# Projection of a four-layer block: order of x parts, last inversions, two spread banks and the query loads

## The diff under test

ScalarE and VectorE split the next chunk's x at the start of a step and no longer behind its product copies and norms. The two inversions of the last chunk stand one step earlier on VectorE, behind that step's norms and ahead of its low parts; the last null norms follow the second of them; ScalarE copies the first inversion behind the product copy. The last two spreads go to two product banks and wait for no earlier spread. The first query loads are issued behind the 24th store and no longer behind the 16th.

```diff
+        def spread_bank(r):
+
+            late = r - (r_number(SPLIT, KEY) + FRONT + 2)
+            return rps[r % 2] if late < 0 else mps[1 + late]
...
-                    if q == 2 * NPAIR - 1:
+                    if q == (SPLIT if normed else 2) * NPAIR - 1:
                         for first_of in (0, NPAIR):
                             eng.wait_ge(s[f"store{first_of % NST}"], 16 * (first_of // NST + 1))
                         for g in range(2):
...
-                    if r >= 2:
+                    if 2 <= r < r_number(SPLIT, KEY) + FRONT + 2:
                         eng.wait_ge(s["used"], r - 1)
                     which = NPAIR if i == KEY else pair(q)
-                    eng.matmul(rps[r % 2][:], t["ebc"][:, which, :], inv_hl[:, (c + back) % 2, :], start=True, stop=True
+                    eng.matmul(spread_bank(r)[:], t["ebc"][:, which, :], inv_hl[:, (c + back) % 2, :], start=True, stop=True
                                ).then_inc(s["r"], 1)
...
-                    if normed and inverted(g, 14) is not None:
+                    if normed and inverted(g, 14) is not None and inverted(g, 14) != SPLIT:
                         inverse_copy(inverted(g, 14))
+                    if normed and chunk(g, 9) is not None and chunk(g, 9) + 1 < NCH:
+                        x_high(chunk(g, 9) + 1)
                     if g <= N:
                         c, i, q = item(g - 1)
...
-                    if chunk(g, 9) is not None and chunk(g, 9) + 1 < NCH:
+                    if not normed and chunk(g, 9) is not None and chunk(g, 9) + 1 < NCH:
                         x_high(chunk(g, 9) + 1)
+                    if normed and inverted(g, 14) == SPLIT:
+                        inverse_copy(SPLIT)
...
-                    eng.tensor_tensor(qn[:, q % NQN, :], qs[:, q % NQS, :], rps[r % 2][:], ALU.mult).then_inc(s["used"], 1)
+                    eng.tensor_tensor(qn[:, q % NQN, :], qs[:, q % NQS, :], spread_bank(r)[:], ALU.mult).then_inc(s["used"], 1)
...
-                    if normed and inverted(g, 13) is not None:
+                    if normed and inverted(g, 13) is not None and inverted(g, 13) < SPLIT:
                         inverse(inverted(g, 13))
+                    if chunk(g, 9) is not None and chunk(g, 9) + 1 < NCH:
+                        x_low(chunk(g, 9) + 1)
                     for c, i in due(g, R_AT + 1) if normed else ():
...
-                    if chunk(g, 9) is not None and chunk(g, 9) + 1 < NCH:
-                        x_low(chunk(g, 9) + 1)
+                    if normed and inverted(g, 12) in (SPLIT, SPLIT + 1):
+                        inverse(inverted(g, 12))
+                    if normed and inverted(g, 12) == SPLIT + 1:
+                        null_norms(SPLIT)
...
-                    if normed and chunk(g, 16) is not None:
+                    if normed and chunk(g, 16) is not None and chunk(g, 16) != SPLIT:
                         null_norms(chunk(g, 16))
```

## What the kernel has to compute

```python
xn = ln(x, g_norm)
q = (xn @ Wq).reshape(b, n, HEADS, DIM_HEAD).transpose(0, 2, 1, 3)   # 16 heads of 64
kv = xn @ Wkv
k, v = (kv[..., :DIM_HEAD], kv[..., DIM_HEAD:])
...
q = l2norm(q) * q_scale
k = l2norm(k) * k_scale
```

## Where the time went without the edit

| what | value |
|---|---|
| time, median of 3 (lowest to highest) | 2155.71 us (2154.24 to 2156.84) |
| profiled execution: its own time, span | 2156.53 us, 2154.7 us |
| TensorE, VectorE, ScalarE, GpSimd busy | 91%, 77%, 62%, 48% |
| 300.67 to 323.70 (one chunk, layer 1): TensorE, VectorE, ScalarE busy, clock, DMA | 21.57, 17.11, 17.03 us, 1.00, 174 GB/s |
| 346.50 to 364.60 (behind the last product) | 7.88, 14.67, 8.88 us, 0.73, 324 GB/s |
| 364.60 to 372.00 (to the attention's first results) | 1.75, 0.02, 1.28 us, 0.50, 248 GB/s |

### One profiled run, no edit

How to read it: one execution, slowest core, us unless ns; L and a number is a source line. 1 busy time by engine, 2 the same in 40 slices (tenths; PEclk the granted TensorE clock), 3 DMA queues, 4 the chain that set the end, 5 groups by cost and what they waited for, 6 DMA issues and landing times. The chain is left out here.

```text
span 2154.7 us, 39274 instructions
## 1 busy us (share of the span) xinstructions
PE 1954.6 (91%) x12122; PEld 1437.5 (67%) x12122; DVE 1655.3 (77%) x4090; ACT 1344.7 (62%) x2922; POOL 1043.9 (48%) x1310
## 2 busy tenths in 40 slices
PE   6998596999999999589999999985796999999988
PEld 5887464766666668466666666675564666666668
DVE  5877866888888877658888788858467888888857
ACT  2223565777777765247777777744575777777753
POOL 1443123666766653206667556623024666766633
PEclk9999697999999999799999999997897999999999
DMA  5630168333333343477888888840465433333333
GB/s 146 195 121 20 48 213 278 108 118 118 118 118 118 118 152 110 143 274 209 250 257 245 246 248 250 269 155 21 137 225 193 133 118 118 118 118 118 118 118 118
DMA packets 248074, 339.38 MB, mean 158 GB/s; under 512 B 28694, under 2 KB 154780, under 8 KB 247868
## 3 DMA queue, kind: packets, MB, share of 16 engines
q1 hardware_dynamic: 247868, 336.86, 50.3%
HBM read 250.62 MB, written 102.91 MB: 164 GB/s over the span
## 5 line engine op out<-in xcount | busy, mean ns | idle before, releaser
L1722 POOL TENSOR_SCALAR at_row<-at_row,at_inv 128x769 f32<-128x769 f32 (+7 forms) x384 | 696.0, 1813 | 413.3 <-DVE at_inv L1878 411.8
L1921 ACT ACTIVATE at_row<-at_row,at_nmax 128x769 f32<-128x769 f32 (+7 forms) x768 | 594.5, 774 | 217.6 <-DVE at_nmax L1895 210.2
L1895 DVE CUSTOM_DVE_ANT_0 at_row<-at_s,bias,at_row 128x768 f32<-128x768 f32 (+7 forms) x768 | 614.4, 810 | 56.0 <-PE at_s L1826 35.4
L1838 PE MATMUL at_t<-ident,at_row 128*128 128x128 f32 x3456 | 530.6, 281 | 2.3 <-ACT at_pt L1916 1.5
L1838 PEld LDWEIGHTS at_t<-ident,at_row 128*128 128x128 f32 x3456 | 390.4, 142 | 206.1 <-issue 112.3
L1825 PE MATMUL at_s<-k_hh,q_hl 128*128 128x512 f32 (+3 forms) x1152 | 461.5, 401 | 33.7 <-SPq L1786 23.0
L1853 PE MATMUL at_o<-at_pt,v 128*64 128x256 f32 (+3 forms) x2688 | 454.8, 454 | 1.7 <-DVE at_pt L1733 1.7
L1826 PE MATMUL at_s<-k_lp,q_h 65*128 65x512 f32 (+3 forms) x1152 | 393.3, 353 | 0.0
L1916 ACT ACTIVATE at_pt<-at_t 128x512 f32<-128x512 f32 (+2 forms) x576 | 308.8, 536 | 117.1 <-PE at_t L1838 114.9
L1733 DVE COPY at_pt<-at_t 128x384 f32<-128x384 f32 (+3 forms) x576 | 281.0, 488 | 115.3 <-PE at_t L1838 114.3
L1853 PEld LDWEIGHTS at_o<-at_pt,v 128*64 128x64 f32 x2688 | 160.7, 136 | 161.2 <-issue 96.2
(11 more groups left out here) (256 smaller groups left out, 2807.4 us busy)
## 6 DMA issues: line engine op xcount, KB each, us to landing
q_dram<-o_in SPq DMA_DIRECT2D x76, 512.0 KB, 3.9
bias<-bands_dram SPq DMA_DIRECT2D x64, 512.0 KB, 5.9
q_hl<-q_dram SPq DMA_DIRECT2D x96, 256.0 KB, 4.2
q_hl<-q_dram SPq DMA_DIRECT2D x192, 128.0 KB, 3.1
bands_dram<-brow_dram SPq DMA_DIRECT2D x2, 8192.0 KB, 32.1
bias<-corners_dram SPq DMA_DIRECT2D x256, 64.0 KB, 4.8
bias<-in_fside SPq DMA_DIRECT2D x32, 448.0 KB, 4.2
q_h<-q_dram SPq DMA_DIRECT2D x48, 256.0 KB, 5.0
```

What stands on the lines that cost most here:

```text
L1722: return eng.tensor_scalar(cells(u), cells(u), inv[:, u % RING:u % RING + 1], None, ALU.mult)
L1838: last = eng.transpose(t_ps[m % NTR][:, c * P:(c + 1) * P], weights(u)[:, here:here + P], t["ident"][:])
L1895: eng.tensor_tensor_reduce(out=weights(u), in0=s_ps[u % 2][:, 0:width], in1=bt[:, lo:lo + width], scale=-1.0, scalar=null_cell(u)[:, 0:1], ...
L1921: eng.activation(cells(u), cells(u), ACT.Exp, scale=-1.0, bias=nmax[:, i:i + 1], accum_out=rsum[:, i:i + 1]).then_inc(s["exp"], 1)
```

## On the chip

New time over old: 0.9959, so close to no change.

| what | before | after |
|---|---|---|
| time, median of 7 runs each on the same chips (lowest to highest) | 2158.11 us (2154.24 to 2161.97) | 2147.83 us (2145.46 to 2158.51) |
| ratio, with 95% interval | | 0.9959 [0.9941, 0.9978] |
| profiled execution: its own time, span | 2156.53 us, 2154.7 us | 2158.51 us, 2156.7 us |

The change makes the kernel 8.8 us faster by the ratio (4.7 to 12.7 us). The profiled execution of after was the slowest of its seven. It lost its time outside the changed code: from the attention's first matmul of layer 1 to the projection's first product of layer 3 it took 1171.98 us, the traces of all other kernels here 1161.8 to 1165.4 us; the excess lies behind the start of layer 2's attention (575.2 us from there, against 567.1 to 570.3 us). So traces are compared by projection, from its first product to the attention's first matmul.

The account below looks back on a forecast made before the run. TensorE was taken to bound the projection of layers 1 and 3, busy 21.6 of 23.0 us. The sum, 2 x (4.5 + 1.5) = 12 us, led from 2155.7 to 2143.7 us, 8 times in 10 between 2138 and 2150.

Parts of the forecast that it names:

- The boundaries: Between chunks of the projection, x parts put first start some 2 us earlier and end TensorE's wait: 4.5 us per layer.
- the product copy behind the high parts: On ScalarE at a chunk boundary: hardly delayed by high parts put first, as ScalarE idles there.
- The tail: From the last product to the attention's first matmul: about 2.3 us to gain, of which 1.5 us per layer was counted.
- the key's low part: In the tail: it leaves the place ahead of the last inversion, 0.68 us.
- the wait for a spread bank: In the tail, behind the last product: this wait of 0.35 us goes.
- the null norms: In the tail: 0.5 us of them leaves the place ahead of the last low parts.
- The query loads: Nine loads, 1.5 MB, just ahead of the last eight stores: they count against the tail, leaving 1.5 of 2.3 us.
- The milder form: At the layer's end, loads push the last stores back 4.9 us per layer while the boundaries still gain: near 2156 us.
- A shorter wait for a slot: In the tail: the 1.3 us slot wait shortens, which may give a little more.

## Review

### Why the prediction was right in its direction, and which term of its sum failed

The main cause of the measured gain (0.9959, 8.8 us) is that TensorE no longer waits for the next x's parts: the last chunk's key comes 4.9 us earlier in each of the two layers. With the x parts moved alone the kernel took 0.9951 of its time (0.9933 to 0.9970), as much as the whole change gains; the other moves together added nothing that the times show. What they gained up to the last norm was lost again at the end of the layer, because the nine query loads now stand ahead of the last eight stores: 4.0 us in layer 1 and 4.3 us in layer 3.

Point by point:

- The boundaries: TensorE was seen to wait 1.5 us at each, parts put first were to start some 2 us earlier, and this was to give 4.5 us per layer. Right: 4.9 us by the trace. A chunk took 23.03 us before and 21.28 after, with TensorE busy in all of it. That the product copy behind the high parts would hardly be late was right too.
- The tail: the key's low part, the wait for a spread bank, the null norms and some smaller things were to give about 2.3 us. The size was right: at the end of the last norm the change is 7.6 us ahead in layer 1, of which 4.9 us came from the boundaries, so 2.7 us from the tail (3.3 us in layer 3). But it depends on there being no wait for a slot on the way: with the query loads put back behind the 16th store, where they had stood, the last norm ended 3.9 us later, and with the inversions and banks moved alone the stretch from the last key to the last norm was 0.1 us longer in layer 1 and 1.1 us shorter in layer 3. What each term gave was not separated.
- The query loads: they were to leave 1.5 of the 2.3 us. This is the step that failed, a term that was mis-sized: the loads were given 0.8 us, and their new place costs 4.0 and 4.3 us. That price was measured with the bias loads issued two stores earlier in both kernels: with the query loads ahead of the last stores 2147.96 us, with them behind the 16th store 2139.49 us, 8.5 us less, and 108.7 us from the projection's first product to the attention against 104.7 in layer 1, with the last norm at the same place. Instead of 1.5 us gained the change loses some 1.5 us per layer between the last key and the attention (43.0 us before, 44.4 and 44.8 after).
- The milder form that the prediction named against itself, 4.9 us per layer from 1.5 MB at 324 GB/s, had nearly the right size, but its end near 2156 us counted no gain behind the boundaries, and there were 2.7 us of it.
- A shorter wait for a slot (1.3 us before, ScalarE's copy of the 23rd pair of heads waiting for the 17th store to land) was to give a little. Its absence gave more than that, and at a place where it was not looked for. With the x parts moved alone, and the loads in their old place behind the 16th store, this wait grows from 1.3 to 2.7 us (layer 1). So putting the loads back, with the rest of the change kept, gains nothing (0.9960): each place has its own wait.

So the tail was forecast with the wrong sign, and the time fell within the stated range only because the boundaries make up most of the sum and the range is wide. By the traces the two projections gave 6.6 us: 9.8 from the boundaries, where 9 were forecast, less 3.2 in the tails, where 3 more were forecast. The timed interval, 4.7 to 12.7 us, excludes neither this nor the forecast 12 us.

What the new wait is made of: SyncE issues the nine loads from 345.41 to 352.24 us, so the 25th store is issued some 4.5 us later than with the loads behind the 16th store and the bias loads early (94.1 against 89.6 us behind the first product). It also lands 5.6 us behind its issue and not 2.7. A ScalarE copy then waits 4.0 us and the next 0.6 us for slots, the last low parts come later, and the landing of the last store takes 4.6 us of SyncE's waiting and no longer 2.8. So SyncE's issuing and the bytes ahead both delay the 25th store; how they share in the 4.0 us at the attention was not separated. At the old place the bytes ahead are what counts: with 2 MB of bias loads 14 us earlier, and nothing else touched, the 17th store was issued at the same time, landed in 2.8 us and not 8.5, and the wait of 2.5 us went. The page "DMA: Bandwidth & Descriptors" of the Trainium skill, section on queues, rings and completion order, says that each DMA engine consumes the descriptors of a ring in order; the traces agree, by the same 8.5 and 2.8 us.

Two things stay open. The inversions alone gave 0.9984 by time, but in the traces between 0.6 us less and 1.3 us more per layer. And the projections of the change give 6.6 us by the traces, the times 8.8 us; the stretch from layer 1's attention to layer 3's projection, in which the change alters nothing, took from 1161.8 to 1165.4 us in seven traces and 1172.0 in the eighth, enough to hide the rest.

### What to carry to other kernels

Before transfers are moved within a queue, look at what stands behind them and when its landing is needed: here 1.5 MB that nobody yet wanted delayed stores whose slots were waited for, and the attentions by 4.0 and 4.3 us. If both places of a transfer are full, move a third one into the lull: the bias loads, issued 14 us earlier where the DMA engines had been 42% busy (300 to 311 us, with the query loads put back), opened the old place and made the rest of the change worth 0.9917 of the time and not 0.9960. And where a placement costs nothing and gains nothing, look for two waits that replace each other before calling the placement neutral.

### What the runs showed of the hardware

A 512 KB store takes 3.4 to 4.2 us to land where the queue is open and 8.5 to 9.3 us at 318 to 345 us behind other traffic, in kernels that differ in nothing but the time at which four loads were issued. The median over the whole span (3.9 us before, 4.5 us after) hides this. One and the same store, the 17th, issued at the same time in both, took 2.8 us in one and 8.5 us in the other.

A small VectorE instruction can take five times its length while GpSimd works. The 128x80 subtraction of two SBUF tiles that ends an inversion took 0.24 us at 309.33 us before, with GpSimd idle, and 1.24 us in the tail, from 347.98 to 349.22 us after, while GpSimd ran two subtractions from 346.61 to 349.13 us. Over all eight kernels traced here it runs 80 times: 68 times with GpSimd idle, in 0.24 to 0.25 us, and 12 times beside a subtraction of GpSimd's, in 1.21 to 1.25 us. At layer 1's end in the kernel with the x parts moved alone, GpSimd had just finished, and the same subtraction took 0.24 us:

```profile
349.65 2.95 POOL L1612 TENSOR_TENSOR o_in<-wo_raw,o_in 128x512 fp32r<-128x512 f32 x2 [1.90 <-ACT o_in L1365]
352.70 0.24 DVE L1541 TENSOR_TENSOR bias<-pj_inv,bias 128x80 fp32r<-128x80 f32 x1
```

After the change, where it had not:

```profile
346.61 2.52 POOL L1623 TENSOR_TENSOR o_in<-wo_raw,o_in 128x512 fp32r<-128x512 f32 x2 [1.68 <-ACT o_in L1370]
347.98 1.24 DVE L1548 TENSOR_TENSOR bias<-pj_inv,bias 128x80 fp32r<-128x80 f32 x1
```

The kernel before had the same 1.24 us in its tail, at 355.04 us, so this is a cost that the change left in place. The page "GPSIMD Engine Reference" of the Trainium skill, key points, says that GpSimd shares its SBUF interfaces with VectorE and that VectorE instructions with two SBUF inputs contend; the traces agree.
